# A relative bias's small transfers on GpSimd's queue instead of SyncE's, and its row made earlier

## Chip, cores and metric

One Trainium2 chip, one of its cores. The metric is the device time of one execution in microseconds, of which the median of several runs is given; the profile is of one execution.

## What is computed

A gated attention block and a feed-forward block over x, 16 rows of 256 tokens with 128 features, each with a layer norm behind it and a residual. The core of the attention, cut to what matters here:

```python
normed = layernorm(layernorm(x), ln_g, ln_b)
v, gate = split(silu(normed @ W_h + b_h))
qk = silu(normed @ W_qk + b_qk)
quad_q, lin_q, quad_k, lin_k = qk[..., None, :] * os_gamma + os_beta
# within groups of 32 tokens:
sim  = quad_q @ quad_k.T / 32 + rel_pos_bias(rel_emb, 32, 128 ** 0.5)   # a 32 x 32 table
attn = relu(sim) ** 2
quad_out = attn @ v
# over the 256 tokens of a row:
lin_out = lin_q @ (lin_k.T @ v / 256)
x = x + norm((gate * (quad_out + lin_out)) @ W_out + b_out + x_normed)
# feed-forward with weights of -1, 0, 1, all float32:
h = silu(x' @ w1 * s1) * (x' @ w2 * s2);  h = gelu(h @ h1 * sh1);  h = gelu(h @ h2 * sh2)
x = x + norm(h @ w3 * s3)
```

## The kernel before

The 4096 tokens are eight chunks of 512, each two rows of 256 (`ROWS`) and four tiles of 128 (`TILES`). Every engine has a program of its own, written out by hand in the order in which it is to run; semaphores alone tie them together. The first two chunks' attention is written out in front. Then a loop runs over the chunks: the feed-forward of chunk i - 1 beside the attention of chunk i. The last chunk's feed-forward runs in two halves.

Float32 products are made from parts: the weights and the activations are rounded to float32r (`att_hi`, `xt_hi`) and what is lost is kept as a low part (`att_lo`, `xt_lo`). ScalarE rounds `att_hi` (L683) and VectorE makes `att_lo` (L925, semaphore `att_split`). The feed-forward's weights are loaded twice: as they are (`ffn`, SP, L293, six pieces), and rounded by the transfer (`ffn_hi`, POOL, L1110, six pieces, 2.88 MB in all; these are the converting transfers). ScalarE sums the low halves of `ffn` piece by piece into `lo_sums` (`sum_ffn_low`, with the tile `scratch` for the values it doesn't need, L644); if the sum is 0, the rounded weights are exact and the loop with `ffn_hi` is taken.

The relative bias: TensorE multiplies `rel` (32 numbers) with the one-hot table `hot` (L491, two products in four instructions) into one row of 1024 numbers in PSUM; ScalarE scales it into `rel_row` (L686, semaphore `rel_row_set`); four transfers of 4 KB each spread it into the four 32 x 32 blocks on the diagonal of `rel_bias` (L299, semaphore `rel_bias_in`). The rest of `rel_bias` is a large negative number, so `relu` clears what lies outside the groups. VectorE waits for all four in front of L942, adds the bias to the similarities (`bias_similarities`, L812), squares (`square_relu`, L819) and adds the linear scores (`weigh_same_tile`, L827). TensorE's `mix` (L388) multiplies these weights with the values `v_tok`, which ScalarE made in two halves (`activations_v`, L622, semaphore `v_set`, one half for each row of tokens).

The orders around the change:

- SP: x of chunk 0, vectors, attention weights, identity, x of chunk 1, W_out, six pieces of `ffn`, x of chunk 2, then the wait for `rel_row_set` and the four pieces of the bias.
- TensorE: nine warm-up products (`keep_busy(WARM_UP)`, L484, on constants that VectorE has set), the row of the bias, the transposes of chunk 0 (`turn_x_hat`, L321), small products for the biases (L500, L503), one more warm-up product, then the projections `qk` (L330 to L335) and `gate`, similarities (L362), linear scores (L371, L375), values (L341 to L344), `mix`.
- ScalarE: rounding of `att_hi`, scaling of the bias row, rounding of x_hat (L633), then the activations.
- POOL: square roots for the layer norm of chunk 0 (L1057, L1062), six issues of `ffn_hi`, the wait for `att_split`, the root of the same statistics for x_norm (`root("x0", 1)`), the root for chunk 1 (`root_x(1)`), the addition of b_out to x_norm (L1077, which VectorE reads at L841), and so on.

Of the kernel before, what the change touches and what calls it, by code (L numbers as in the profile page):

```python
# [28 lines left out]
P = 128  # L29
# [5 lines left out]
GROUP = 32  # L35
# [7 lines left out]
MAX_DIST = 128  # L43
EPS = 1e-5
KEEP_BUSY = 1
WARM_UP = 9
WAIT_NORM, WAIT_SPLIT = 3, 5
MASKED = -1e38

# [2 lines left out]
FFN_COLS = W3 + KF * DIM  # L52
FFN_PIECES = [(c, min(c + 2 * FFN, FFN_COLS)) for c in range(0, FFN_COLS, 2 * FFN)]
# [20 lines left out]
BF16 = mybir.dt.bfloat16  # L74
# [5 lines left out]
def build(nc, x, att_w, ffn_w, vectors, bias_v, b_out, rel_emb, one_hot, identity, out):  # L80
    ctx = ExitStack()
    with ctx:
        def sb(name, shape, dt=F32):
            return ctx.enter_context(nc.sbuf_tensor(name, shape, dt))

        def sem(name):
            return ctx.enter_context(nc.semaphore(name))
# [3 lines left out]
        att_hi = sb("att_hi", [P, WOUT], F32R)  # L91
        att_lo = sb("att_lo", [P, WOUT], F32R)
        ffn = sb("ffn", [P, FFN_COLS])
        ffn_hi = sb("ffn_hi", [P, FFN_COLS], F32R)
        low_halves = ffn[:, :].bitcast(U16).rearrange("p (n h) -> p n h", h=2)[:, :, 0]
        scratch = sb("scratch", [P, FFN_COLS], BF16)
        vec = sb("vec", [P, VEC_COLS])
        ident = sb("ident", [P, P])
        hot = sb("hot", [BUCKETS, GROUP * GROUP])
# [1 line left out]
        rel_row = sb("rel_row", [1, GROUP * GROUP])  # L101
        rel_bias = sb("rel_bias", [P, P])
# [43 lines left out]
        x1t_lo = sb("x1t_lo", [P, CHUNK], F32R)  # L146
        silu_h0 = sb("silu_h0", [P, 2 * KF, CHUNK])
        silu_t, h0 = silu_h0[:, 0:KF, :], silu_h0[:, KF:2 * KF, :]
        h0_hi = sb("h0_hi", [P, KF, CHUNK], F32R)
        h0_lo = sb("h0_lo", [P, KF, CHUNK], F32R)  # L150
        gelu_t = sb("gelu_t", [P, KF, CHUNK])
        att_g = gelu_t[:, 0:2, :].rearrange("p m n -> p (m n)")[:, 0:WOUT]
# [43 lines left out]
        consts_set, att_scaled, att_rounded, att_split = (  # L196
            sem("consts_set"), sem("att_scaled"), sem("att_rounded"), sem("att_split"))
        lnb_set, bias_ps, bias_added, bias_split = sem("lnb_set"), sem("bias_ps"), sem("bias_added"), sem("bias_split")
        rel_ps, rel_row_set, rel_bias_in, gqk_set = (
            sem("rel_ps"), sem("rel_row_set"), sem("rel_bias_in"), sem("gqk_set"))  # L200
        ffn_hi_in = [sem(f"ffn_hi_in{p}") for p in range(len(FFN_PIECES))]
# [11 lines left out]
        qk_set, v_set, gate_set = sem("qk_set"), sem("v_set"), sem("gate_set")  # L213
# [28 lines left out]
        def follows_another(i):  # L242
            return not (isinstance(i, int) and i == 0)

        def x_norm_of(i):

            if not follows_another(i):
                return "x0", 0, x_res
            return "x", i - 1, x_in1 if isinstance(i, int) and i == 1 else x_in
# [16 lines left out]
        @block.sync  # L266
        def _(sp):
            def load_x(i):

                if not isinstance(i, int):  # L270
                    sp.wait_ge(x_hat_set, i)
                    sp.wait_ge(x_normed, i)
                sp.dma_start(x_in[:, :, :], x_chunks[i]).then_inc(x_loaded, 16)

            def load_residual(i):

                if follows_another(i):
                    sp.wait_ge(x1_set, i)
                sp.dma_start(x_res[:, :, :], x_chunks[i]).then_inc(res_loaded, 16)

            def store(f):
                sp.wait_ge(out_ready, f + 1)
                sp.dma_start(out_chunks[f], y_out[:, :, :]).then_inc(out_free, 16)

            sp.sem_inc(out_free, 16)
            load_residual(0)
            sp.dma_start(vec[:, :], vectors).then_inc(vec_in, 16)
            sp.dma_start(att[:, 0:WOUT], att_w[:, 0:WOUT]).then_inc(att_in, 16)
            sp.dma_start(ident[:, :], identity).then_inc(ident_in, 16)
            sp.dma_start(x_in1[:, :, :], x_chunks[1]).then_inc(x1_loaded, 16)  # L290
            sp.dma_start(att[:, WOUT:ATT_COLS], att_w[:, WOUT:ATT_COLS]).then_inc(out_w_in, 16)
            for p, (a, b) in enumerate(FFN_PIECES):
                sp.dma_start(ffn[:, a:b], ffn_w[:, a:b]).then_inc(ffn_in[p], 16)  # L293
            load_x(2)

            sp.wait_ge(rel_row_set, 1)
            for g in range(P // GROUP):
                s = slice(g * GROUP, (g + 1) * GROUP)
                sp.dma_start(rel_bias[s, s], rel_row[:, :].rearrange("p (k q) -> p k q", q=GROUP)  # L299
                             ).then_inc(rel_bias_in, 16)  # L300
            with sp.Fori(1, CHUNKS - 2) as i:
                load_residual(i)
                load_x(i + 2)
                store(i - 1)
            load_residual(CHUNKS - 2)
            store(CHUNKS - 3)
            load_residual(CHUNKS - 1)
            store(CHUNKS - 2)
            for f, (s, tiles, b) in HALVES:
                sp.wait_ge(out_ready, f + 1)  # L310
                sp.dma_start(out_chunks[CHUNKS - 1][:, tiles[0]:tiles[-1] + 1, :],
                             y_out[:, tiles[0]:tiles[-1] + 1, :]).then_inc(out_free, 16)
            sp.wait_ge(out_free, 16 * (CHUNKS + 2))
# [3 lines left out]
        def _(pe):  # L317
# [60 lines left out]

            def mix(i, blocks=range(KH)):

                pe.wait_ge(v_set, 2 * i + 2)
                pe.wait_ge(other_set, i + 1)
                for k in blocks:
                    pe.wait_ge(gate_set, KH * i + k + 1)
                    for r in range(ROWS):
                        pe.wait_ge(same_set, ROWS * i + r + 1)
                        for t in range(2):
                            last = pe.matmul(bank[B_GATE[k]][:, r * ROW:(r + 1) * ROW],  # L388
                                             v_tok[:, 2 * r + t, k * P:(k + 1) * P],
                                             weights[:, r, 2 * t:2 * t + 2, :].rearrange("p a q -> p (a q)"),  # L390
                                             start=(t == 0), stop=(t == 1))
                    last.then_inc(mix_ps, 1)
# [88 lines left out]
            def keep_busy(products, b=B_SPARE):  # L481

                for n in range(products):
                    pe.matmul(bank[b][:, :], h0_hi[:, 0, 0:P], h0_hi[:, 0, :], start=True, stop=True)  # L484

            pe.wait_ge(consts_set, 1)
            keep_busy(WARM_UP)

            pe.wait_ge(rel_in, 32)
            for n in range(2):  # L490
                last = pe.matmul(bank[B_REL[n]][0:1, :], rel[:, :], hot[:, n * CHUNK:(n + 1) * CHUNK],  # L491
                                 start=True, stop=True)
            last.then_inc(rel_ps, 1)

            pe.wait_ge(ident_in, 16)
            turn_x_hat(0)
# [5 lines left out]
            for k in range(KH + 1):  # L502
# [9 lines left out]
            pe.wait_ge(bias_split, 1)  # L512
            project_v(0)
            mix(0)
            turn_x_hat(1)
            pe.wait_ge(out_w_in, 16)
# [9 lines left out]
            pe.matmul(bank[B_SPARE][0:1, 0:len(FFN_PIECES)], ones[:, :], lo_sums[:, :],  # L526
                      start=True, stop=True).then_inc(lo_ps, 1)
            mix(1)
            keep_busy(WAIT_NORM, B_V[1])
            turn_x1_hat(0)  # L530
# [74 lines left out]
        def _(act):  # L605
# [25 lines left out]
            def round_x_hat(i):  # L631
                act.wait_ge(xt_ps, i + 1)
                act.copy(xt_hi[:, :], bank[B_TURN][:, :]).then_inc(xt_hi_set, 1)  # L633
# [45 lines left out]
                act.dma_start(bias_raw[row:row + 1, :], bias_v).then_inc(bias_in, 16)  # L679
            act.dma_start(bout[:, :], b_out.partition_broadcast(P)).then_inc(bout_in, 16)  # L680

            act.wait_ge(att_scaled, 1)
            act.copy(att_hi[:, :], att_g).then_inc(att_rounded, 1)  # L683
            act.wait_ge(rel_ps, 1)
            for n in range(2):
                last = act.mul(rel_row[:, n * CHUNK:(n + 1) * CHUNK], bank[B_REL[n]][0:1, :], float(DIM) ** 0.5)  # L686
            last.then_inc(rel_row_set, 1)
            round_x_hat(0)
            act.wait_ge(gqk_set, 1)
            activations_qk(0)  # L690
# [352 lines left out]
        def _(pool):  # L1043
# [21 lines left out]
            def root_x(i):  # L1065
                name, n, source = x_norm_of(i)
                if follows_another(i):
                    root(name, n, twice=True)
                else:

                    root(name, 0, once=False, twice=True)

            def add_b_out(i):
                pool.wait_ge(x_normed, i + 1)
                if follows_another(i):
                    pool.wait_ge(y_att_set, i)
                pool.tensor_tensor(x_norm_b[:, :, :], x_norm[:, :, :],  # L1077
                                   bout[:, :].unsqueeze(1).broadcast_to([P, TILES, DIM]),
                                   ALU.add).then_inc(norm_b_set, 1)
# [26 lines left out]

            pool.wait_ge(consts_set, 1)
            root_x(0)
            for p, (a, b) in enumerate(FFN_PIECES):
                pool.dma_start(ffn_hi[:, a:b], ffn_w[:, a:b]).then_inc(ffn_hi_in[p], 16)  # L1110
            pool.wait_ge(att_split, 1)
            root("x0", 1)
            root_x(1)
            pool.wait_ge(bout_in, 16)
            add_b_out(0)
            root("att", 0)
# [93 lines left out]
```

## Time and profile before

| | |
|---|---|
| median of 3 runs | 314.02 us (312.62 to 314.56) |
| profiled execution | 313.07 us |
| its span | 311.3 us |
| mean granted clock of TensorE | 0.971 of full speed |

PE is TensorE's matmuls, PEld its weight loads, DVE is VectorE, ACT ScalarE, POOL GpSimd and SP SyncE; a q behind a name means the queue that issues. Times count from the start of the span. L12 is line 12 of the kernel, and where a helper records an operation, the helper's line stands. The profile lists busy time by engine, the span in 40 slices, the transfers, the chain of work that ended last and the costliest groups of instructions; the trace behind it gives every instruction with its start and its length. Matmuls overlap in their pipeline, so the length of one is longer than the step from its start to the next one's.

### The profile page before, as it was taken

How to read it: one execution, taken by the hardware profiler on the slowest of the kernel's cores; microseconds unless marked ns; L12 is line 12 of the kernel's file. 1: busy time of each engine (PE TensorE's matmuls, PEld its weight loads, DVE VectorE, ACT ScalarE, POOL GpSimd, SP SyncE). 2: the span in 40 equal slices, each digit the busy share in tenths (PEclk: the TensorE clock that was granted, in tenths of full speed). 3: DMA queues.
4: the chain of work that ended last, by engine and by line, in shares of the span. 5: the costliest groups of instructions: out<-in, count | busy, mean ns of one | idle time of the engine just before them, and what ended most of it. 6: DMA issues, size and time to landing. Idle time of an engine off the chain costs nothing.

```text
span 311.3 us, 5001 instructions
## 1 busy us (share of the span) xinstructions
PE 289.4 (93%) x1568; PEld 243.1 (78%) x1568; DVE 233.2 (75%) x677; ACT 176.5 (57%) x290; POOL 117.1 (38%) x156
## 2 busy tenths in 40 slices
PE   6945979899999999999999999999999999999990
PEld 3644867688987898888988898889888898777990
DVE  4605585897788868986989778886898678757854
ACT  2550562367655674558356765567355845676980
POOL 2521123513482336333561348333633354112702
PEclk9795989999999999999999999999999999999997
DMA  6990010001020102001020102010200002000011
GB/s 159 397 373 12 2 34 0 2 1 35 3 67 0 34 0 67 0 0 34 1 66 0 34 0 67 0 34 0 67 0 0 0 0 67 0 2 0 2 34 39
DMA packets 14913, 12.71 MB, mean 41 GB/s; under 512 B 1043, under 2 KB 13205, under 8 KB 14901
## 3 DMA queue, kind: packets, MB, share of 16 engines
q1 hardware_dynamic: 13792, 9.47, 10.1%
q0 software_dynamic: 864, 2.88, 2.5%
q10 hardware_dynamic: 244, 0.20, 0.2%
q8 instruction: 7, 0.11, 0.2%
q14 instruction: 6, 0.04, 0.0%
HBM read 10.44 MB, written 2.10 MB: 40 GB/s over the span
## 4 chain that ended last, share of the span: by engine, by line
PE 82%; DVE 6%; DMA 4%; ACT 2%; issue 2%; POOL 2%; SPq 1%; DVEq 0%; POOLq 0%
PE bank L415 25%; PE bank L416 24%; PE bank L388 10%; DMA rel_bias<-rel_row 4%; PE bank L398 4%; PE bank L371 2%; PE bank L362 2%; PE bank L375 2%; PE bank L484 2%; PE bank L478 1%; PE bank L406 1%; PE bank L341 1%; PE bank L343 1%; PE bank L342 1%; PE bank L354 1%
## 5 line engine op out<-in xcount | busy, mean ns | idle before, releaser
L663 ACT ACTIVATE gelu_t<-bank,vec 128x512 f32<-128x512 f32 (+1 forms) x72 | 47.1, 654 | 52.9 <-PE bank L416 52.4
L415 PE MATMUL bank<-h_hi,ffn_hi 128*128 128x512 f32 (+1 forms) x180 | 66.3, 377 | 0.5 <-DVE h_lo L880 0.5
L416 PE MATMUL bank<-h_lo,ffn_hi 128*128 128x512 f32 (+1 forms) x180 | 64.9, 369 | 0.0
L415 PE MATMUL bank<-g_hi,ffn_hi 128*128 128x512 f32 (+1 forms) x144 | 51.9, 370 | 0.0
L416 PE MATMUL bank<-g_lo,ffn_hi 128*128 128x512 f32 (+1 forms) x144 | 51.9, 370 | 0.0
L388 PE MATMUL bank<-weights,v_tok 128*128 128x256 f32 x128 | 32.6, 413 | 8.4 <-DVE weights L827 8.4
L415 PEld LDWEIGHTS bank<-h_hi,ffn_hi 128*128 128x128 f32 x180 | 33.8, 188 | 7.3 <-issue 1.0
L655 ACT ACTIVATE silu_h<-bank,vec 128x512 f32<-128x512 f32 (+1 forms) x36 | 23.0, 641 | 29.0 <-PE bank L416 29.0
L416 PEld LDWEIGHTS bank<-h_lo,ffn_hi 128*128 128x128 f32 x180 | 33.8, 188 | 5.1
L894 DVE TENSOR_TENSOR h_lo<-gelu_t,h_hi 128x512 fp32r<-128x512 f32 (+1 forms) x36 | 26.7, 760 | 12.8 <-ACT h_hi L665 12.8
L388 PEld LDWEIGHTS bank<-weights,v_tok 128*128 128x128 f32 x128 | 26.1, 209 | 12.6 <-issue 8.6
L1092 POOL TENSOR_SCALAR h_hi<-silu_h 128x512 fp32r<-128x512 f32 (+1 forms) x36 | 26.2, 729 | 21.9 <-DVE silu_h L874 21.9
L415 PEld LDWEIGHTS bank<-g_hi,ffn_hi 128*128 128x128 f32 x144 | 27.0, 188 | 5.2 <-issue 0.2
L416 PEld LDWEIGHTS bank<-g_lo,ffn_hi 128*128 128x128 f32 x144 | 27.0, 188 | 5.1
L415 PE MATMUL bank<-x1t_hi,ffn_hi 128*128 128x512 f32 (+1 forms) x72 | 28.0, 394 | 1.3 <-DVE silu_h L874 0.5
L874 DVE SCALAR_TENSOR_TENSOR silu_h<-bank,vec,silu_h 128x512 f32<-128x512 f32 (+1 forms) x36 | 24.5, 686 | 5.1 <-ACT silu_h L655 5.1
L880 DVE TENSOR_TENSOR h_lo<-silu_h,h_hi 128x512 fp32r<-128x512 f32 (+1 forms) x36 | 23.2, 643 | 5.0 <-POOL h_hi L1092 5.0
L416 PE MATMUL bank<-x1t_lo,ffn_hi 128*128 128x512 f32 (+1 forms) x72 | 26.2, 369 | 0.0
L894 DVE TENSOR_TENSOR g_lo<-gelu_t,g_hi 128x512 fp32r<-128x512 f32 (+1 forms) x36 | 23.4, 663 | 3.6 <-ACT g_hi L665 3.4
L1084 POOL TENSOR_SCALAR head_t<-qk_t,vec 128x512 f32<-128x512 f32 x12 | 12.4, 1041 | 32.7 <-ACT qk_t L608 32.7
L665 ACT ACTIVATE g_hi<-bank,vec 128x512 fp32r<-128x512 f32 (+1 forms) x36 | 23.6, 655 | 0.0
L665 ACT ACTIVATE h_hi<-bank,vec 128x512 fp32r<-128x512 f32 (+1 forms) x36 | 23.3, 648 | 0.0
(124 smaller groups left out, 562.6 us busy)
## 6 DMA issues: line engine op xcount, KB each, us to landing
ffn<-in_ffn_w SPq DMA_DIRECT2D x5, 512.0 KB, 9.6
ffn_hi<-in_ffn_w POOLq DMA_DIRECT2D x5, 512.0 KB, 11.4
x_res<-in_x SPq DMA_DIRECT2D x8, 256.0 KB, 2.9
x_in<-in_x SPq DMA_DIRECT2D x7, 256.0 KB, 2.9
out_x<-y_out SPq DMA_DIRECT2D x7, 256.0 KB, 2.4
att<-in_att_w SPq DMA_DIRECT2D x1, 320.0 KB, 4.7
ffn<-in_ffn_w SPq DMA_DIRECT2D x1, 256.0 KB, 14.4
ffn_hi<-in_ffn_w POOLq DMA_DIRECT2D x1, 256.0 KB, 14.1
```

What stands on the lines that cost most here:

```text
L388: last = pe.matmul(bank[B_GATE[k]][:, r * ROW:(r + 1) * ROW], v_tok[:, 2 * r + t, k * P:(k + 1) * P], weights[:, r, 2 * t:2 * t + 2, :].re ...
L398: last = pe.matmul(bank[B_TOK][:, cols(t)], gated_t[:, k, cols(t)], att[:, WOUT + k * DIM:WOUT + (k + 1) * DIM], start=(k == 0), stop=(k = ...
L415: pe.matmul(ps, ffn_hi[:, w], hi, start=start, stop=False)
L416: return pe.matmul(ps, ffn_hi[:, w], lo, start=False, stop=stop)
L655: act.activation(silu_t[:, m, s], bank[b0 + 2 * m % 4][:, s], ACT.Silu, scale=col(C_S1 + m)).then_inc(silu_set, 1)
L663: act.activation(gelu_t[:, m, s], bank[b0 + m][:, s], ACT.Gelu, scale=col(scale + m))
L665: act.activation(hi[:, m, s], bank[b0 + m][:, s], ACT.Gelu, scale=col(scale + m)).then_inc(hi_set, 1)
L874: dve.scalar_tensor_tensor(h0[:, m, s], bank[b0 + 2 * m % 4 + 1][:, s], col(C_S2 + m), silu_t[:, m, s], ALU.mult, ALU.mult).then_inc(h0_se ...
L880: dve.tensor_tensor(h0_lo[:, m, s], h0[:, m, s], h0_hi[:, m, s].bitcast(F32), ALU.subtract).then_inc(h0_lo_set, 1)
L894: dve.tensor_tensor(lo[:, m, s], gelu_t[:, m, s], hi[:, m, s].bitcast(F32), ALU.subtract).then_inc(lo_set, 1)
L1084: last = pool.tensor_scalar(head_t[:, h, :], qk_t[:, :], col(C_GAMMA + h), col(C_BETA + h), ALU.mult, ALU.add)
L1092: pool.tensor_scalar(h0_hi[:, m, s], h0[:, m, s], 1.0, 0.0, ALU.mult, ALU.add).then_inc(h0_hi_set, 1)
```

## The change

The four pieces of the bias leave SP's program and stand in POOL's, behind the root of chunk 0, with their wait for `rel_row_set`. POOL's six converting transfers move behind the roots of x_norm and of chunk 1. ScalarE scales the row ahead of its rounding of the attention weights. The nine warm-up products become five ahead of the row's products and three behind them. In `mix`, the wait for both halves of the values becomes one for each half, in front of the first products that read it. `scratch` is no tile of its own any more: it lies in `silu_h0`.

```diff
-WARM_UP = 9
+WARM_UP = 5, 3
@@ tiles
-        scratch = sb("scratch", [P, FFN_COLS], BF16)
         silu_h0 = sb("silu_h0", [P, 2 * KF, CHUNK])
+        scratch = silu_h0[:, :, :].rearrange("p m n -> p (m n)").bitcast(BF16)
@@ SP, ahead of its loop
-            sp.wait_ge(rel_row_set, 1)
-            for g in range(P // GROUP):
-                s = slice(g * GROUP, (g + 1) * GROUP)
-                sp.dma_start(rel_bias[s, s], rel_row[:, :].rearrange("p (k q) -> p k q", q=GROUP)
-                             ).then_inc(rel_bias_in, 16)
@@ TensorE, mix
-                pe.wait_ge(v_set, 2 * i + 2)
                 pe.wait_ge(other_set, i + 1)
                 for k in blocks:
                     pe.wait_ge(gate_set, KH * i + k + 1)
                     for r in range(ROWS):
                         pe.wait_ge(same_set, ROWS * i + r + 1)
+                        if k == 0:
+                            pe.wait_ge(v_set, 2 * i + r + 1)
@@ TensorE, start
             pe.wait_ge(consts_set, 1)
-            keep_busy(WARM_UP)
+            keep_busy(WARM_UP[0])
 
             pe.wait_ge(rel_in, 32)
             for n in range(2):
                 last = pe.matmul(bank[B_REL[n]][0:1, :], rel[:, :], hot[:, n * CHUNK:(n + 1) * CHUNK],
                                  start=True, stop=True)
             last.then_inc(rel_ps, 1)
+            keep_busy(WARM_UP[1])
@@ ScalarE, start
-            act.wait_ge(att_scaled, 1)
-            act.copy(att_hi[:, :], att_g).then_inc(att_rounded, 1)
             act.wait_ge(rel_ps, 1)
             for n in range(2):
                 last = act.mul(rel_row[:, n * CHUNK:(n + 1) * CHUNK], bank[B_REL[n]][0:1, :], float(DIM) ** 0.5)
             last.then_inc(rel_row_set, 1)
+            act.wait_ge(att_scaled, 1)
+            act.copy(att_hi[:, :], att_g).then_inc(att_rounded, 1)
@@ POOL, start
             root_x(0)
-            for p, (a, b) in enumerate(FFN_PIECES):
-                pool.dma_start(ffn_hi[:, a:b], ffn_w[:, a:b]).then_inc(ffn_hi_in[p], 16)
+
+            pool.wait_ge(rel_row_set, 1)
+            for g in range(P // GROUP):
+                s = slice(g * GROUP, (g + 1) * GROUP)
+                pool.dma_start(rel_bias[s, s], rel_row[:, :].rearrange("p (k q) -> p k q", q=GROUP)
+                               ).then_inc(rel_bias_in, 16)
             pool.wait_ge(att_split, 1)
             root("x0", 1)
             root_x(1)
+            for p, (a, b) in enumerate(FFN_PIECES):
+                pool.dma_start(ffn_hi[:, a:b], ffn_w[:, a:b]).then_inc(ffn_hi_in[p], 16)
```

## Rows read from the trace of the kernel before

**Rows 1.** The page: busy tenths of TensorE in 40 slices of the span

```profile
PE   6945979899999999999999999999999999999990
```

**Rows 2.** Chain that ended last, 0 to 70 (start, us, what); then a wait

```profile
11.53 13.40 DMA rel_bias<-rel_row
24.96 0.70 DVE sim_b L812
...
27.05 5.50 PE bank L388 x16
...
DVE sim_b L812 <- DMA rel_bias<-rel_row: 8.8, 1, 8.8
```

**Rows 3.** Timeline, 15 to 29 us (start, us, engine, line, operation)

```profile
15.81 0.38 DVE L757 BATCH_NORM_AGGREGATE mv_x<-bn_x 128x2 f32<-128x6 f32 x4
16.92 1.64 POOL L1062 TENSOR_TENSOR rstd_x<-arg_x,minus_half 128x8 f32<-128x8 f32 x1
18.95 0.28 PE L344 MATMUL bank<-bias_rows,ones_r 128*128 128x256 f32 x1
19.26 0.60 ACT L622 ACTIVATE v_tok<-bank 128x512 f32<-128x512 f32 x1 [0.35 <-PE bank L344]
27.15 1.11 DVE L763 TENSOR_SCALAR x_hat<-x_in,mv_x,rstd_x 128x128 f32<-128x128 f32 x4
```

**Rows 4.** Stretches: us; busy PE, PEld, DVE, ACT, POOL; clock; DMA share; GB/s

```profile
6.55:10.15 3.60, 3.56 (x15) 1.24 (x15) 2.47 (x7) 2.25 (x4) 3.60 (x7) 1.00 0.75 285
10.15:13.55 3.40, 3.40 (x10) 2.75 (x11) 1.73 (x6) 0.92 (x2) 1.54 (x3) 0.51 1.08 416
15.00:19.00 4.00, 4.00 (x37) 4.00 (x36) 1.05 (x8) 2.18 (x4) 2.02 (x3) 1.00 1.08 401
27.05:30.65 3.60, 3.60 (x9) 2.88 (x10) 2.24 (x9) 0.00 (x0) 1.21 (x1) 0.50 0.01 2
44.30:47.70 3.40, 3.40 (x9) 2.68 (x9) 2.72 (x10) 0.00 (x0) 1.51 (x2) 0.51 0.00 0
52.10:311.30 259.20, 250.04 (x1378) 212.23 (x1378) 206.43 (x583) 155.78 (x254) 103.10 (x132) 0.99 0.07 20
```

**Rows 5.** Issues with KB and us to landing; L1110's issues and landings; packets, 10.9 to 11.2

```profile
ffn<-in_ffn_w SPq DMA_DIRECT2D x1, 256.0 KB, 14.4
hot<-in_one_hot ACTq DMA_DIRECT2D x1, 128.0 KB, 3.2
bout<-in_b_out ACTq DMA_DIRECT2D x1, 64.0 KB, 5.8
rel<-in_rel_emb ACTq DMA_DIRECT2D x1, 0.1 KB, 1.7
...
7.03 3.42 POOL L1110 DMA_DIRECT2D ffn_hi<-in_ffn_w  x6
...
DMA to landing us min/median/max: 7.5/12.1/14.1
...
q0 software_dynamic: 8, 0.03, 28.8%
```

**Rows 6.** Timeline, 35 to 53 us

```profile
35.47 0.69 DVE L841 TENSOR_TENSOR y_att<-bank,x_norm_b 128x512 f32<-128x512 f32 x1 [1.15 <-PE bank L398]
...
52.10 0.47 PE L415 MATMUL bank<-x1t_hi,ffn_hi 128*128 128x512 f32 x1 [0.34 <-DVE x1t_lo L867]
```

**Rows 7.** Timeline, 2 to 9 us

```profile
2.34 4.21 PE L484 MATMUL bank<-h_hi 128*128 128x512 f32 x9 [2.34 <-DVE bias_raw L913]
6.48 2.01 PE L491 MATMUL bank<-hot,rel 32*1 32x512 f32 x4
7.19 0.72 ACT L683 CAST att_hi<-gelu_t 128x640 fp32r<-128x640 f32 x1 [3.99 <-DVE gelu_t L922]
8.26 0.82 DVE L925 TENSOR_TENSOR att_lo<-gelu_t,att_hi 128x640 fp32r<-128x640 f32 x1
8.53 1.06 ACT L686 ACTIVATE rel_row<-bank 1x512 f32<-1x512 f32 x2 [0.61 <-PE bank L491]
```

## Prediction

> **What bounds the kernel now.** I read four views, from the whole to one wait. The page comes first: its slices show TensorE at nine tenths almost everywhere except in the first eight, with 4 and 5 in the third and fourth [rows 1]. So the steady state is TensorE's own, and nothing in it can be won by moving a small transfer; the ramp in front of it, some 52 us until the first product of the first layer [rows 6], is a chain of single waits. The chain that ended last says which: the last of the four pieces of the relative bias, issued by SP at 11.53, lands 13.40 us later, and only then does VectorE add the bias (L812), square it (L819) and make the weights (L827); the products of `mix` start at 27.05 [rows 2]. The waits agree: 8.8 us of VectorE for this transfer, once [rows 2]. VectorE had been free since 16.19 (15.81 + 0.38), and TensorE since 19.23, when the last value product ended [rows 3]. The third view is the granted clock: it stands at full speed (2.4 GHz) while the first chunk's scores and values are made, and is at half (1.2 GHz) when `mix` starts, after TensorE had been idle from 19.23 to 27.05, and stays so until 30.65 [rows 4]. The idle time is thus paid twice.
>
> Why do 4 KB take 13.4 us? All transfers of SP go through one hardware queue, and behind the weights (L293, the last of them 14.4 us to landing) even a small one waits. POOL's first converting piece was issued at 7.03 and landed after 7.5, ahead of much that SP had issued before it; a 64 KB row on ACT's queue landed after 5.8 [rows 5].
>
> **Part 1: the pieces go through POOL, the converting transfers behind them.** On POOL's own queue nothing is ahead of them. No row shows a small transfer on it, so I bound the time from issue to landing. Below: 1.7 us, the shortest of any queue. Above: 7.5 us, POOL's first converting piece, which carried 512 KB [rows 5]. For the value between I split that 7.5: the queue moved no packet between 7.0 and 10.9 and had its first by 11.2 [rows 5], which is 3.9 us of latency after the issue at 7.03; at half of the 416 GB/s that the engines moved then [rows 4] (the other queue took the other half) the 512 KB take 2.5 us; 7.5 less 3.9 and 2.5 leaves 1.1 for the end. A piece of 4 KB then needs 3.9 + 0.3 + 1.1 = 5.3 us. I take this, since it comes from the same queue under the same load. POOL issues one in 0.57 us (3.42 for six, [rows 5]), so the last of four is issued 3 x 0.57 = 1.7 us after the first, and all have landed 7.0 us after `rel_row_set`.
>
> When is that? Part 2 gives 9.1, so they land at 16.1. When are they needed? The path from L812 to the first product of `mix` takes 27.05 - 24.96 = 2.1 us [rows 2], and TensorE is busy with the value products until 19.23 [rows 3]. A landing up to 17.1 costs nothing, and with a front that is 0.9 later (part 2) up to 18.0. The wait of 8.8 us goes, and the landing has 1.9 us of cover; each microsecond beyond is paid in full. At a latency of 7.5 the landing would be 18.3, a loss of 0.3.
>
> What is late next is the products' other input. The change also moves `v_set` inside `mix`, so that the first row asks for one half of the values only. ScalarE's second half ends at 19.26 + 0.60 = 19.86, the first long before [rows 3]. With the old wait `mix` could not start before 19.9; with the new one it starts where TensorE comes free, at 19.25, and the first row's four instructions cover the rest. The start moves from 27.05 to 19.25: **-7.8 us**. In the steady chunks the values are long done when `mix` comes, and no row shows TensorE waiting for them; the number of waits in a chunk hardly changes, and I put this at 0.
>
> With no idle time ahead of it `mix` finds the full clock that TensorE has then [rows 4]. Nine of its instructions ran in 3.60 us at half clock, the rest in 1.9 at full (5.50 less 3.60) [rows 2, 4]; at full the nine take 1.8: **-1.8 us**.
>
> The moves on POOL. Its roots for chunk 0 and 1 stand behind the wait for `rel_row_set` and four issues. The first, after these, would end near 12.7, well ahead of the root for chunk 1, which follows VectorE's statistics of 16.19 [rows 3]. Its root for chunk 1 starts when VectorE's statistics are done and ends at 18.56; VectorE comes to it at about 18.5 and has x_hat and x_norm (1.11 us each) done by 20.8, while the first half of `mix`, 1.8 of its 3.7 us, ends at 21.1: hidden by 0.3 us only. The six converting issues now run from 18.6 to 22.0, ahead of the sum for x_norm_b (1.27 us, L1077), which ends at 23.3 instead of 22.1; L841 needs it at 35.47 - 9.6 = 25.9 [rows 6]: hidden. The converting transfers took up to 14.1 us to landing [rows 5]; the last, issued at 21.4, is there by 35.5. The first layer (L415) starts at 52.10 [rows 6], and will at about 43: 7.5 us of cover, and one for one behind it.
>
> The Trainium skill speaks against this part. Its page DMA: Bandwidth & Descriptors, section Issuing engines are not separate DMA queues, says that DMAs of all engines end on the same 16 DMA engines and interleave, so that another issuing engine saves only sequencer time. The 5.8 us of ACT's row beside SP's up to 14.4 [rows 5] speak for interleaving without waiting one's turn behind the other queue. As a mechanism of this kernel its strict reading is the third rival below.
>
> **Part 2: the row is made first.** TensorE now runs five warm-up products, then the four for the row, then three. One warm-up takes 0.45 at the start (the ninth ended at 6.5, from 2.34) [rows 7]. Five end at 4.6; both inputs have landed by then (ScalarE issues them first of all, and they take 1.7 and 3.2 us [rows 5]). The four row products took 2.01 us at full clock, with the nine warm-ups behind them [rows 7]. With five behind them, 2.2 us of work, I expect them at half: `mix` too rose only after 3.6 us of full products [rows 4], and narrow products (32 rows, one column) did not hold the clock: from 6.55 to 10.15 TensorE was busy with them and other small ones for 3.56 us, and then it fell to half [rows 4]. At half they take 4 x 0.86 = 3.4 and end at 8.0, not 8.5. ScalarE's two scalings (1.06) end at 9.1, not 9.6. So the row is hardly earlier; its lead comes from the queue.
>
> Rounding the weights (0.72) moves behind it, 9.1 to 9.8 instead of 7.2 to 7.9; VectorE's low part (0.82) to 9.9 to 10.7. Three warm-ups at half (0.43 each) end at 9.3, so the transposes, which stood directly behind the row's products and their end at 8.5, start 0.8 later. The small bias products behind them at half clock add 0.1 to 0.3. From there TensorE runs unbroken to the projections [rows 7], and the heads, similarities, scores and values follow it one by one. Front: **+0.9 us**. Bounds: 0 if the clock is up in time, since x_hat is there at 8.4 at the earliest; -1.0 if the three warm-ups also keep it up after 10.15, since the 2.3 us of products from 10.15 to the end of `qk`'s would take half; +1.3 if all waits add.
>
> **Part 3: scratch shares silu_h0.** ScalarE writes both in its own order, and VectorE's h0 waits for ScalarE: 0. The work up to the first layer has the same instructions.
>
> **Sum.** -7.8 - 1.8 + 0.9 = -8.7 us. The profiled execution was 313.07 us with a span of 311.3, 0.95 below the median of 314.02. From it: 313.07 - 8.7 = 304.4; from the median, which I predict, 314.02 - 8.7 = **305.3**. Open beside this: the second `mix` also ran 3.4 us at half clock (44.30 to 47.70), after TensorE had waited for 1.9 us [rows 4, 6]. The same pause remains, moved; if the clock holds through it another 1.7 us go. It is as open in other executions of the kernel before, so I count it at 0 and keep it for the lower end.
>
> **Rivals.**
> 1. *The clock comes up in time in front.* For it: TensorE is busy without a break. Against: the fall at 10.15 after narrow products. Front 0 to -1.0, sum -9.6 to -10.6, 304.4 to 303.4; with the second `mix` at full 301.7. 30%.
> 2. *The pieces land late on POOL's queue*: 1 to 5 us past the cover, for instance if each waits between the weights' packets or POOL writes its many 128-byte runs slowly (before, no such issue stood on POOL). The 8.8 us shrink but don't go; `mix` finds the low clock again if the gap nears that of before. 306.3 to 310.3, 17%.
> 3. *The move buys nothing.* If the pieces wait for all that SP issued, as behind one queue, only the converting 2.88 MB are no longer ahead: at some 405 GB/s [rows 4] that is 7.1 us, landing 24.9 - 7.1 = 17.8, which the cover of 18.0 still takes. Only if they land at 24 or later is the time within 1% of before. 4%. The skill's rule by itself, taken strictly, would give that 17.8 and thus no other sum.
> 4. *Slower*: the converting transfers, issued 11.5 us later, become the last thing that the first layer waits for. To end behind the old start at 52.1 the last would need over 30 us from issue, against 14.1 at most. Price: one for one from there. 3%.
>
> **Chances.** Likeliest as summed: 46%, its own range 304 to 307. A change within 1% (3 us) can hardly be told from none by three runs that spread over 1.9 us. Faster by over 1% (below 310.9) takes in the likeliest, rival 1 and nearly all of rival 2: 92%. Same 5%, slower 3%. The range of 80% leaves out the ends of rivals 1 and 2: 302.3 to 308.3.
>
> **What would show it.** VectorE's wait for rel_bias at L812 gone or under 1 us; pieces 5 to 6 us from issue to landing; `mix` at about 20.2, at full clock, 3.6 us long instead of 5.5; the row products 3.4 us long at half clock, the transposes at 9.3; no wait of TensorE for ffn_hi; the first layer at about 43.4; the rest, from there to the end, 259 us as before [rows 4]. The prediction is wrong if the pieces land after 18, if a wait for the roots or x_norm takes the place of the old one, or if that rest changes by more than 1 us.

## The result, and the profile after

| | before | after |
|---|---|---|
| median | 314.29 us (312.62 to 315.18, 4 runs) | 305.69 us (304.39 to 306.72, 4 runs) |
| profiled execution | 313.07 us | 304.39 us |
| its span | 311.3 us | 302.5 us |

The ratio is 0.973, with a 95% interval of 0.9667 to 0.9793: 8.6 us less by the medians, where 8.7 was forecast. Ratios, here and below, leave out executions over 1.5% above the fastest of the same kernel, while medians count them. The page's slices of TensorE no longer show the dip in the third and fourth slice [rows 1]. The line of its clock had read 7, 5 and 8 tenths in the second, fourth and sixth slice and now reads 9; it is shown first as it was before, then the two lines of the changed kernel; the last section shows that a 9 in its first slices need not mean full speed:

```profile
PEclk9795989999999999999999999999999999999997
```

```profile
PE   6999798999999999999999999999999999999990
PEclk9999999999999999999999999999999999999997
```

The chain that ended last, 0 to 60 us, in the changed kernel (start, us, what), answers to [rows 2]. The transfer of the bias is not in it. From 2.34 on it is TensorE's own work without a break up to the scores; then come the values, in pieces too small to be listed, and `mix`:

```profile
2.34 2.50 PE bank L479 x5
4.84 3.50 PE bank L486 x4
8.34 1.58 PE bank L479 x3
9.92 0.85 PE bank L315 x4
...
18.98 0.89 PE bank L369 x8
21.77 3.62 PE bank L383 x16
25.42 0.70 DVE gated_t L831
```

The timeline of the changed kernel gives the pieces behind it (most lines of the kernel are numbered four to six lower than before):

```profile
8.38 1.07 ACT L680 ACTIVATE rel_row<-bank 1x512 f32<-1x512 f32 x2 [5.17 <-PE bank L486]
9.75 2.21 POOL L1109 DMA_DIRECT2D rel_bias<-rel_row  x4 [2.61 <-ACT rel_row L680]
12.99 0.77 PE L479 MATMUL bank<-h_hi 128*128 128x512 f32 x1
13.57 0.63 PE L324 MATMUL bank<-xt_hi,att_hi 128*128 128x512 f32 x1
18.66 0.66 DVE L808 SCALAR_TENSOR_TENSOR sim_b<-bank,rel_bias 128x512 f32<-128x512 f32 x1
21.49 0.28 PE L338 MATMUL bank<-bias_rows,ones_r 128*128 128x256 f32 x1
21.61 3.77 PE L383 MATMUL bank<-weights,v_tok 128*128 128x256 f32 x16
37.08 3.69 PE L383 MATMUL bank<-weights,v_tok 128*128 128x256 f32 x16 [0.71 <-DVE weights L823]
43.40 0.48 PE L410 MATMUL bank<-x1t_hi,ffn_hi 128*128 128x512 f32 x1 [0.33 <-DVE x1t_lo L863]
```

The landings of line 1109, and of the converting transfers (line 1115), us from issue to landing:

```profile
DMA to landing us min/median/max: 5.0/5.1/5.5
...
DMA to landing us min/median/max: 4.3/6.0/8.6
```

The last piece, issued at about 11.5, is there by 16.5 to 17, and VectorE, which comes to L808 at 18.66, does not wait for it at all. `mix` starts at 21.61, directly at the end of the value products, and runs at full clock: 3.77 us for 5.50 before [rows 2]. The first layer starts at 43.40 for 52.10 [rows 6], 8.70 us earlier, and what follows is unchanged, 259.10 us for 259.20 [rows 4]:

```profile
43.40:302.50 259.10, 249.94 (x1378) 212.14 (x1378) 206.35 (x583) 155.80 (x254) 102.85 (x132) 0.99 0.07 20
```

Two terms of the sum, however, were not as forecast, and they cancel. The values end at 21.77 instead of 19.23 [rows 3], so the front cost 2.5 us, not 0.9. And the second `mix` (37.08) takes 3.69 us instead of 5.38, which was counted at nothing. Its row in the kernel before:

```profile
44.09 5.38 PE L388 MATMUL bank<-weights,v_tok 128*128 128x256 f32 x16 [0.57 <-DVE weights L827]
```

Added up: 27.05 - 21.61 = 5.4 us won at the start of the first `mix`, 1.7 at its clock, 1.7 at the second's: 8.8, for 8.7 in the trace.

### The profile page after: what moved, and what is told of

It is laid out like the page before. It is cut to its first block, busy times and chain, and to the rows that moved or that the text cites. A ratio compares the mean times of both kernels' runs of the same rounds, so it can differ in the third digit from the quotient of the medians.

```text
span 302.5 us, 5001 instructions
## 1 busy us (share of the span) xinstructions
PE 288.4 (95%) x1567; PEld 241.0 (80%) x1567; DVE 233.3 (77%) x677; ACT 176.5 (58%) x290; POOL 119.4 (39%) x160
## 4 chain that ended last, share of the span: by engine, by line
PE 87%; DVE 6%; POOL 2%; issue 2%; ACT 2%; DVEq 0%; POOLq 0%
PE bank L410 25%; PE bank L411 25%; PE bank L383 9%; PE bank L393 4%; PE bank L356 2%; PE bank L365 2%; PE bank L369 2%; PE bank L479 2%; PE bank L473 1%; PE bank L401 1%; PE bank L486 1%; PE bank L348 1%; PE bank L315 1%; PE bank L349 1%; PE bank L350 1%
## 5 line engine op out<-in xcount | busy, mean ns | idle before, releaser
L383 PE MATMUL bank<-weights,v_tok 128*128 128x256 f32 x128 | 29.2, 381 | 0.7 <-DVE weights L823 0.7
L383 PEld LDWEIGHTS bank<-weights,v_tok 128*128 128x128 f32 x128 | 23.6, 190 | 3.9 <-issue 1.0
L1080 POOL TENSOR_SCALAR head_t<-qk_t,vec 128x512 f32<-128x512 f32 x12 | 12.4, 1039 | 32.7 <-ACT qk_t L604 32.7
```

The source lines that it names most:

```text
L1080: last = pool.tensor_scalar(head_t[:, h, :], qk_t[:, :], col(C_GAMMA + h), col(C_BETA + h), ALU.mult, ALU.add)
```

## The experiments

Two questions stood open: what exactly lets the pieces land early, and what the front costs. Each time is a median; the kernel before, run beside them on the same chips, had medians of 312.5 to 314.6.

**Only the front.** The kernel before with `WARM_UP = 5, 3` and the row scaled ahead of the weights' rounding; pieces and converting transfers as before.

```diff
-WARM_UP = 9
+WARM_UP = 5, 3
@@ ScalarE: scaling of the row, then rounding of att_hi
```

> The kernel before with the front alone: five and three warm-ups, the row scaled ahead of the weights' rounding; pieces on SP, converting transfers early. Theory A: the values end 2.5 us later (21.8), but VectorE still waits for the pieces until about 24.9, so 0 against the kernel before, 314.3 within 1 us. Rival C: the row is there earlier, so the pieces are, and the time falls by over 1 us.

Measured: 314.81 us against 314.62, ratio 1.0002 (0.9979 to 1.0025). Landing (line 299) and the wait:

```profile
DMA to landing us min/median/max: 13.7/13.9/14.0
...
DVE sim_b L813 <- DMA rel_bias<-rel_row: 6.8, 1, 6.8
```

The values end 3.0 us later than before (the last begins at 21.96 instead of 18.95), and the wait is 2 us shorter; in the median the transfer hides the front's cost. The front wins nothing by itself.

**Only the queue.** The kernel before with the pieces on POOL and the converting transfers behind the roots; nine warm-ups, the old order on ScalarE, the old wait for both halves of the values.

> The kernel before with one thing changed: the pieces of the bias in POOL's queue and the converting transfers behind the roots. Theory A: this is the whole gain, 303 to 305 us, pieces 5 to 5.5 us to landing; mix starts near 19.9, when the second half of the values is there (the old wait for both halves). Rival C (the order of row and warm-ups carries part of the gain): slower than the changed kernel by over 1 us.

Measured: 301.59 us (301.17 to 302.37), ratio 0.9573 (0.9537 to 0.9608). It beats the changed kernel, and theory A's range by 1.4 us. Repeated in more executions:

> The kernel with the queue alone once more, in more executions: its first four gave 301.2 to 302.4, all with the clock up early, while the same front with the wait for each half gave 302.8 to 307.1. Theory G (the moment at which the clock rises against the kernel's start is a matter of the single execution, and decides up to 4 us in front and 1.7 at the second mix): executions from 301 to 307 here too, median 303 to 306. Rival H (the moved wait for the values costs the difference): again 301 to 302.5 throughout.

Measured: 302.80 us (300.95 to 307.98), ratio 0.9627 (0.9588 to 0.9665). One execution of the six was 307.98, so the spread is there, as theory G has it, but the centre is still near 302: the ten of both together have a median of 302.0, below G's 303 to 306. Rival H, that the moved wait costs something, is not settled by this and comes up again below.

In the profile of the first of these runs VectorE still waits for the pieces. TensorE's front ran at full clock there, so the scores were ready before the pieces landed:

```profile
DVE sim_b L807 <- DMA rel_bias<-rel_row: 1.6, 1, 1.6
...
16.76 0.69 DVE L807 SCALAR_TENSOR_TENSOR sim_b<-bank,rel_bias 128x512 f32<-128x512 f32 x1 [1.64 <-DMA rel_bias<-rel_row]
18.28 0.76 DVE L822 SCALAR_TENSOR_TENSOR weights<-bank,attn 128x256 f32<-128x256 f32 x2
```

TensorE, too, stands still in front of `mix`:

```profile
17.87 0.28 PE L338 MATMUL bank<-bias_rows,ones_r 128*128 128x256 f32 x1
18.19 0.60 ACT L617 ACTIVATE v_tok<-bank 128x512 f32<-128x512 f32 x1 [0.35 <-PE bank L338]
18.85 3.71 PE L382 MATMUL bank<-weights,v_tok 128*128 128x256 f32 x16 [0.70 <-ACT v_tok L617]
```

The old wait for both halves of the values ends last, at 18.79. But a wait for each half would have won next to nothing here: the weights started at 18.28, and `mix` followed their start by 0.57 us in the kernel before (26.48 to 27.05), which is 18.85 again. Where the pieces are early enough, as in the changed kernel, `mix` does follow the values with no gap.

**Queue or bytes?** Two edits come together in the change: the pieces have another queue, and 2.88 MB of converting transfers no longer run beside them. The first run undoes the queue alone.

```diff
+            sp.wait_ge(rel_row_set, 1)        # the four pieces, SP, behind load_x(2)
-            pool.wait_ge(rel_row_set, 1)      # the converting transfers stay behind POOL's roots
```

> The changed kernel, but the four pieces go through SP's queue as before, behind its weights; the converting transfers stay late. Tells the queue from the bytes. Theory A in its strict form (a piece waits for all that stands ahead in its own queue): that queue is now alone, so it empties about 7 us earlier and the pieces land at about 17 to 18; the need is at 18.7 to 19.5, so the time is that of the changed kernel, 305.7, within 1 us. Rival D (SP's queue keeps small pieces for other reasons than the bytes ahead): landing still 13 us after the issue, near 24, 4 us or more slower than the changed kernel.

Measured: 304.38 us (304.31 to 304.80), ratio 0.9656 (0.9623 to 0.9690). Landing (line 299), then the wait:

```profile
DMA to landing us min/median/max: 6.3/6.7/7.1
...
DVE sim_b L814 <- DMA rel_bias<-rel_row: 0.4, 1, 0.4
```

So in the changed kernel SP's queue does as well, once the converting bytes are out of the way: 1.3 us less than the changed kernel, a little outside theory A's 1 us. In this profile TensorE's clock rose near 12.4 us, in that of the changed kernel near 15.9, so the difference need not be the queue's. The last piece, issued at 11.4, is there at about 17.7; the prediction's third rival had worked out 17.8. VectorE's wait of 0.4 is hidden behind the values, which end at 20.35. The queues' bytes from 12 to 16 us show why, first in the kernel before, then in this run (packets, MB, share of the 16 engines' time): SP's queue moved 0.82 MB beside POOL's 0.81, and 1.49 MB alone.

```profile
q1 hardware_dynamic: 216, 0.82, 54.1%
q0 software_dynamic: 214, 0.81, 53.8%
```

```profile
q1 hardware_dynamic: 920, 1.49, 98.1%
```

The second run issues the converting transfers at 12.38, directly behind the pieces, instead of at 21.49:

```diff
+            for p, (a, b) in enumerate(FFN_PIECES):   # POOL, directly behind the pieces, ahead of the roots
+                pool.dma_start(ffn_hi[:, a:b], ffn_w[:, a:b]).then_inc(ffn_hi_in[p], 16)
```

> The changed kernel with the converting transfers issued directly behind the pieces, ahead of the roots; the pieces stay on POOL's queue. The other half of the question: does POOL's queue suffice when the converting bytes share the engines? If pieces in their own queue only take turns with others (theory A): landing 5 to 6 us after issue, the time of the changed kernel within 1 us, 304.5 to 306.5. If the bytes matter on any queue (theory E in its strict form): landing over 7 us and a wait at the first similarities.

Measured: 306.47 us (304.69 to 306.72), ratio 0.9728 (0.9680 to 0.9776), that of the changed kernel. Landing (line 1109):

```profile
DMA to landing us min/median/max: 4.9/5.0/5.2
```

With the converting transfers ahead of the pieces, in the same queue:

> The changed kernel with the converting transfers issued ahead of the pieces, both on POOL. If a small piece waits for the bytes ahead in its own queue and only for these, the pieces land behind 2.88 MB that share the engines with SP's 2.88 MB: near 23 to 25, 13 us after the issue, VectorE waits some 5 us, 311 to 315 us. If POOL's queue lets small pieces pass, the time of the changed kernel, 305.7.

Measured: 314.10 us (312.37 to 315.68), ratio 1.0000 (0.9968 to 1.0032): the whole gain is gone. The wait is 8.0 us where some 5 were expected. The pieces' landing (line 1112), then the wait:

```profile
DMA to landing us min/median/max: 12.0/12.2/13.3
...
DVE sim_b L808 <- DMA rel_bias<-rel_row: 8.0, 1, 8.0
```

The smallest edit that follows is the kernel before with only POOL's six converting issues moved behind the roots:

> The kernel before with POOL's six converting transfers moved behind the roots and nothing else: the pieces stay on SP. Theory E (after the run with the pieces on SP: it is the converting bytes out of the way that let the pieces land early, not POOL's queue): pieces land at 17 to 18, mix starts at 19.3 to 20, 301.5 to 304 us, within 1.5 us of the run with the queue alone. Theory A in its first form (the gain is the other queue): 308 or more.

Measured: 305.77 us (304.63 to 306.22), ratio 0.9715 (0.9669 to 0.9761). The pieces landed 5.1 to 5.7 us after the issue and VectorE didn't wait, so theory A in its first form falls. The time, however, missed theory E's range by 1.8 us, and lay 3.8 above the 302.0 of the queue alone, from which this kernel differs in nothing but the queue of the pieces; all four executions lie above nine of those ten. In the profiled execution TensorE's front ran at half clock until between 17 and 18 us, and the row was ready only at 11.1. The cases side by side (the two with nine warm-ups have the old wait for the values and the old order on ScalarE):

| pieces | converting transfers | warm-ups | landing, us | time, us |
|---|---|---|---|---|
| SP | early (front only) | 5, 3 | 13.9 | 314.8 |
| SP | late | 5, 3 | 6.7 | 304.4 |
| POOL, behind them | early | 5, 3 | 12.2 | 314.1 |
| POOL, ahead of them | early | 5, 3 | 5.0 | 306.5 |
| POOL | late | 5, 3 | 5.1 | 305.7 |
| SP | late | 9 | 5.3 | 305.8 |
| POOL | late | 9 | 5.1 and 4.9 | 302.0 |

What the fast cases share is not the pieces' queue but that POOL's converting transfers are issued after the pieces. A piece on SP waits for what stands ahead of it there: issued last at 11.4 it landed at 17.7, and issued last at 13.1 it landed at 18.2. That queue moved little more than half as many bytes while the other one was full. A piece on POOL, as far as these runs go, waits only if POOL's own bulk is ahead.

Whether POOL's queue is worth something beside this depends on the front. With five warm-ups it saves 1.6 us of landing, which the front's length hides. With nine and the clock up early it would not be hidden: there VectorE was ready at 15.1 us, POOL's last piece let it start at 16.76, and a landing at 17.7, as on SP, would start `mix` 2.1 us later, near 19.8 instead of 18.85. So I estimate about 1 us for the queue in such executions, from these rows. The other 2.8 of the 3.8 us would be the clock of the front. No profile shows SP's queue with an early clock, and the two kernels ran on different chips, so this split is not shown.

Not tried: pieces on POOL ahead of bulk that has already begun on a third queue; in the run with the converting transfers directly behind them, the pieces had landed (16.9 us) before much of that bulk moved.

**What the front costs.** The changed kernel with nine warm-ups ahead of the row and none behind:

> The changed kernel with nine warm-up products ahead of the row's and none behind them. Theory A (the front's 2.5 us were lost because the row's narrow products ran at half clock and the clock then stayed down until 16 us): the row's four products take about 2.0 us, the values end near 19.3 and mix starts there; the pieces, issued from 9.7, land by 16.7, just in time; 2 to 2.5 us faster than the changed kernel, 303.3 or so, unless the pause before the second mix again drops the clock (then 305). Rival B (the early row is needed: with the row later, VectorE waits for the pieces): a wait of over 1 us for rel_bias at the first similarities, and no gain.

Measured: 304.32 us (301.55 to 307.21), ratio 0.9613 (0.9569 to 0.9656). The profiled execution, 306.8 us, was one of the long ones: the row's products took 3.57 us there as well, at half clock in spite of nine warm-ups. VectorE did not wait for the pieces there, which speaks against rival B, though only for a front at half clock; theory A's clock didn't come up reliably. The same with the old order on ScalarE:

> The changed kernel with nine warm-up products ahead of the row and the weights rounded ahead of the row's scaling, as before; the pieces' new queue and the wait for each half of the values stay. If the front's edits only cost (theory A): 301 to 302 with the clock up when the row's products run, 303 to 305 in executions in which it is not, median 302.5, against 305.7 of the changed kernel. If the scaling first is worth something, it is slower than the run with nine warm-ups and the new order on ScalarE (304.3).

Measured: 306.54 us (302.81 to 307.13), ratio 0.9729 (0.9679 to 0.9780). This is 4 us above the median that theory A gave, and four of six executions lie even above its 303 to 305 for a low clock. Taken by its own condition it would say that scaling the row first is worth 2.2 us, but the six of either run lie between 301.55 and 307.21, so that is not shown.

It also differs from the kernel with the queue alone in nothing but the moved wait, and is 4.5 us slower: rival H again. The second `mix` in the two profiles, the queue alone first:

```profile
34.14 3.69 PE L382 MATMUL bank<-weights,v_tok 128*128 128x256 f32 x16 [0.59 <-DVE weights L822]
```

```profile
36.09 5.38 PE L383 MATMUL bank<-weights,v_tok 128*128 128x256 f32 x16 [0.70 <-DVE weights L823]
```

With the moved wait TensorE idles 0.1 us longer in front of it, and the second `mix` ran at half clock in seven of the eight profiles of fast kernels with the moved wait, but at full in all three of fast kernels with the old one. Against the moved wait as the cause of the whole difference stands that the kernel with the old wait and the pieces on SP, which ran on the same chip as this one, was slow as well (305.8), and that on a third chip the moved wait (302.0, the wide row below) was no slower than the old one (302.8). The kernel before took 314.1 to 314.6 us on these three chips, so they hardly differ for it. Chip, moved wait and chance of the single execution are not separated by these runs.

The clock rose near 5.6 us in the profiled execution, and fell at 9.1. Beside it the first run with the queue alone, whose work in front is the same: it kept the full clock. Busy time and clock of two stretches, first of the queue alone, then of this one:

```profile
9.20:13.50 4.30, 3.82 (x19) 2.66 (x18) 2.84 (x8) 2.47 (x5) 3.55 (x6) 1.00 1.03 423
```

```profile
9.20:13.50 4.30, 4.30 (x14) 2.96 (x13) 1.80 (x6) 0.59 (x1) 3.44 (x6) 0.50 1.01 413
13.50:15.80 2.30, 2.30 (x7) 1.77 (x6) 1.20 (x3) 1.92 (x3) 0.00 (x0) 0.50 0.95 337
```

The row's products took 1.9 us in both (6.30 to 8.17 in the first), and 3.57 at half clock in the run before this one; the values' last product began at 17.87 in the queue alone and at 20.52 here. A lead, not a cause: here and in the second run with the wide row below, where the clock also fell, TensorE had idled 0.70 and 0.68 us for x_hat in front of the transposes, and 0.28 and 0.15 in the two runs with the queue alone, where it held; but the kernel before fell at 10.2 without such a pause.

The Trainium skill says on its page TensorE: Matmul & The Clock Gate, in Part 1 (The HAM clock gate), that the chip's look at TensorE's activity runs freely and does not restart with a kernel, so that one and the same kernel meets the rise at another point in each execution. The traces agree that the point moves: with nine warm-ups the rise came at about 5.6 to 6.8 us in some profiles and between 17 and 18 in three, and the kernel with the wide row showed both. The Trainium skill's page puts this variation at 500 ns to either side. Here it was some 11 us, so that something else must decide as well, and what it is stays open.

Without the three warm-ups behind the row:

> The changed kernel without the three warm-ups behind the row. Theory A: at half clock the three cost 1.3 us in front of the transposes, which can start when x_hat is there, at 8.3 to 8.4; so the values end 1.3 us earlier and the time is 304.4 against 305.7. Rival F (the three bring the clock up sooner): the clock rises later, and the time is the same or higher.

Measured: 305.74 us (305.18 to 306.13), ratio 0.9726 (0.9682 to 0.9769): no faster than the changed kernel's 305.69. In the profile the transposes start at 8.64, 1.1 us earlier, but the clock rises at 16.7 instead of 15.9, and the second `mix` fell to half. The values end 0.4 us earlier only (the last begins at 21.07 for 21.49). This is what rival F says, but one profile of each cannot tell it from a difference between executions: the three products cost 1.1 us in front of the transposes, and whether they bring it back by an earlier rise stays open.

The last two runs asked whether it is the narrowness of the row's products that spoils the clock. They use all 128 columns of the array:

```diff
-                last = pe.matmul(bank[B_REL[n]][0:1, :], rel[:, :], hot[...], ...)
+                last = pe.matmul(bank[B_REL[n]][:, :], rel[:, :].broadcast_to([BUCKETS, P]), hot[...], ...)
```

> As the run with nine warm-ups and the old order on ScalarE, but the row's two products use all 128 columns of the array (the 32 numbers repeated over 128 columns, the same instructions and the same length otherwise; only one of the 128 equal rows is read). Theory J (narrow products are what let the clock fall or keep it from rising in front): the clock stands at full through the front in most executions, median 301 to 303.5. Rival G alone (only the moment counts): 302.8 to 307.1, median near 306 as with the narrow row.

> The wide row once more, in six further executions: its first six gave 301.3 to 302.3 four times, then 305.0 and 306.9. Narrow rows with nine warm-ups have so far given a median of 304.0 over 22 executions of three kernels. Theory J (the wide row helps the clock): median 301.5 to 303 again, under a third of the executions above 304. Rival G (only the moment of the rise counts): a median of 303.5 to 306, no better than the narrow rows.

Measured: 302.02 us (301.26 to 306.88), ratio 0.9620 (0.9576 to 0.9664), then 304.06 us (301.87 to 305.58), ratio 0.9698 (0.9644 to 0.9753). The first looked like theory J, the second took it back: in its profile the clock is at half again. All twelve have a median of 302.8. The 22 with narrow rows, which I had put at 304.0 in the expectation, have in truth 303.1. On the chip of the first, the queue alone had 302.80 against its 302.02. The number of columns makes no difference that can be seen; that these products use only 32 rows of the array was left as it is and not tried.

```profile
6.24 1.98 PE L486 MATMUL bank<-hot,rel 32*128 32x512 f32 x4
...
9.20:13.50 4.30, 4.30 (x15) 2.96 (x14) 1.94 (x6) 0.70 (x2) 3.45 (x6) 0.51 1.03 418
```

Between five and nine warm-ups there is a difference. The 16 executions of the four fast kernels with five lie between 304.31 and 306.72; of the 22 with nine and the pieces on POOL, eight lie below 302.4, and seven above 306.4. The four executions with nine and the pieces on SP lie between 304.63 and 306.22. Nine gave the clock a chance to be up for the row, five did not: in all six profiles with five the row's products took 3.5 us or more.

## Why the prediction was right, and where it wasn't

- *The wait is gone.* Shown for the changed kernel: no wait in front of L808, and the gain is lost when the pieces stand behind 2.88 MB on POOL. With a front at full clock 1.6 and 1.5 us of it come back (the two runs with the queue alone).
- *Landing after 5.3 us.* Measured 5.0 to 5.5. Split from the first converting transfer (latency, data, end), the estimate held within 0.3 us. It is not a constant of the queue: two profiles with a later row had 4.1 to 4.8. The first bound, 1.7, would have been far off.
- *The new queue is the cause.* This was wrong as a reason, though not in the sum. The prediction gave the gain to POOL's empty queue and kept the bytes taken out of SP's way as a rival, with 17.8 us for the landing; with the pieces on SP and the bulk late it measured 17.7, and 304.4 us. Its heading, that the move buys nothing, didn't follow from that number: a landing within the cover gives the full gain. The move of the converting issues carries the changed kernel's whole gain; the move of the pieces added none with five warm-ups, and perhaps 1 us (my estimate above) where the clock is up early. The Trainium skill's page DMA: Bandwidth & Descriptors says in Issuing engines are not separate DMA queues that another issuing engine saves only sequencer time. In the changed kernel's time that came out, in the landing it did not: with the converting transfers late, the pieces took 6.7 us on SP and 5.1 on POOL. The Trainium skill says on the same page, in Queues, rings and completion order that each DMA engine takes turns between the queues, and the two halves of 0.82 and 0.81 MB agree.
- *`mix` at 20.15.* It started at 21.61, since the front was later; it did start straight behind the values.
- *`mix` at full clock, -1.8.* 5.50 to 3.77 us, -1.7.
- *Front +0.9.* This step failed: the term was mis-sized; it measured 2.5 us, beyond its own upper bound of 1.3. The row's products at half clock (3.50 for 3.4) and the start of the transposes (9.71 for 9.3) were nearly right. The miss lies behind them: from the transposes to the first product of `qk` it took 3.86 us (9.71 to 13.57), against 2.48 before (11.01 less 8.53 there), 1.4 us more where 0.1 to 0.3 was forecast. I had counted these small products by what they stream and not by their rows in the trace, though two thirds of that stretch (8.53 to 10.15) had run at full clock before.
- *The second `mix` at 0.* It ran at full clock in the profiled execution, 1.7 us less, and at half in the other seven profiles with the moved wait (5.38 us with the pieces on SP, for one). It was kept for the lower end of the range as open, and it is. The moved wait, which the prediction put at 0, adds 0.1 us of idle time in front of it. That it covered the front's miss in the sum is luck. Of the changed kernel's four executions two took 304.39 and 304.77, with a mean granted clock of 0.995 and 0.994, and two 306.72 and 306.62, with 0.988. Only the first is profiled, but the 2 us between the pairs are what a second `mix` at half clock costs, and the median lies between the pairs.
- *Covers.* x_norm_b, the roots and the converting transfers (8.6 us at most, from 24.2) stayed off the path, as forecast. The root for chunk 1 ended at 21.5, though, not at 18.56, and VectorE waited 0.67 us for it.

So the time was right within 0.4 us although the front's term was 1.6 us too small, since half of the executions made up for it at the second `mix`. The number alone would not have told that.

## What to carry to other kernels

Before giving a small late transfer a new queue, ask what is ahead of it in its own and what drains beside it: issuing the bulk that is needed late after it did nearly the same here without another queue. When work is put in front of a ramp, look at the speed at which it will run, not the one at which it ran; here products that took 2 us behind nine warm-ups took 3.5 behind five. And try each edit by itself: the move of both sets of transfers alone, with a median of 302.0 over ten executions, was better than the whole change, and the front's edits, which looked like its second half, brought nothing that a run shows. When executions of one kernel spread over 7 us, as some do here, run the two kernels of a comparison side by side and more than once: 306.5 and 302.0 for kernels that differ in one wait tell little when each ran on another chip.

## What was not expected of the hardware

- With nine warm-ups, one and the same kernel (the queue alone) took from 300.95 to 307.98 us. The profiles of the kernels with nine show what such a spread can come from: TensorE's values ended at 17.9 us where the clock rose near 6 us and held, and at 22.7 where it came only between 17 and 18, and the second `mix` adds 1.7 at half clock. The execution of 307.98 itself was not profiled.
- The clock's column can read 1.00 although the products run at half, and not even the rise near 15.9 us stands in it: in the changed kernel the four products of the row take 3.56 us in the stretch below, one in 0.87 us, while the column says 1.00. In front, the step from one product to the next is the better clock.

```profile
4.77:8.33 3.56, 3.56 (x6) 0.39 (x5) 2.43 (x13) 0.00 (x0) 1.21 (x2) 1.00 0.60 180
```
